# Attention by 64-token windows: scores of 160 columns, values moved to partitions 0 to 79 by DMA, an unsplit output product

**Profiler page.** How to read it: one execution, slowest core, us unless ns; L and a number is a source line. 1 busy time by engine, 2 the same in 40 slices (tenths; PEclk the granted TensorE clock), 3 DMA queues, 4 the chain that set the end, 5 groups by cost and what they waited for, 6 DMA issues and landing times. The chain is left out here.

```text
span 737.9 us, 13032 instructions
## 1 busy us (share of the span) xinstructions
PE 594.8 (81%) x3466; PEld 427.5 (58%) x3466; DVE 492.3 (67%) x1573; ACT 426.1 (58%) x1351; POOL 384.5 (52%) x475
## 2 busy tenths in 40 slices
PE   2415799998779879998899879998897677999980
PEld 2313588877545546655566545665455565788770
DVE  4786455555549998888887898788863483444445
ACT  2142467666337667876688656886665224666650
POOL 4362477775245555565465645546521115777750
PEclk9999899999899999999999999999987779999995
DMA  8311122221234433333233422333200001112115
GB/s 261 98 44 53 34 74 89 87 72 38 81 48 70 70 50 55 56 47 68 44 52 51 72 44 44 59 51 64 45 16 1 15 1 32 52 51 55 52 40 175
DMA packets 34247, 44.44 MB, mean 60 GB/s; under 512 B 6112, under 2 KB 18784, under 8 KB 34176
## 3 DMA queue, kind: packets, MB, share of 16 engines
q0 software_dynamic: 15232, 27.02, 19.9%
q1 hardware_dynamic: 16832, 15.53, 6.9%
q10 hardware_dynamic: 2112, 1.05, 0.5%
HBM read 18.54 MB, written 8.26 MB: 36 GB/s over the span
## 5 line engine op out<-in xcount | busy, mean ns | idle before, releaser
L899 ACT ACTIVATE scratch<-bank,neg_max 128x144 f32<-128x144 f32 x256 | 95.2, 377 | 84.6 <-DVE neg_max L1290 83.8
L824 ACT ACTIVATE hidden<-bank 128x512 f32<-128x512 f32 x110 | 65.7, 598 | 92.6 <-PE bank L422 52.2
L1576 POOL DMA_DIRECT2D hidden<-hidden x84 | 71.6, 1001 | 63.6 <-DVE hidden L1283 62.9
L1554 POOL DMA_INDIRECT y_rows<-values,to_row x78 | 77.7, 996 | 43.8 <-DVE values L1243 25.8
L1547 POOL DMA_INDIRECT values<-x_rows,from_row x78 | 76.5, 981 | 25.2 <-issue 23.9
L1290 DVE TENSOR_REDUCE neg_max<-bank 128x2 f32<-128x288 f32 x128 | 57.9, 452 | 43.7 <-PE bank L637 42.4
L1235 DVE TENSOR_TENSOR h_lo<-bank,h_hi 128x512 fp32r<-128x512 f32 x78 | 53.9, 691 | 43.6 <-ACT h_hi L860 43.5
L584 PE MATMUL bank<-w,h_hi 128*128 x312 | 79.3, 331 | 0.8 <-DVE values L1243 0.8
L644 PE MATMUL bank<-ident,scratch 128*128 128x128 f32 x256 | 52.0, 285 | 33.6 <-ACT probs_t L909 28.5
L1283 DVE TENSOR_TENSOR hidden<-bank,tables 128x512 f32<-128x512 f32 x106 | 71.9, 679 | 9.9 <-DMA scratch<-hidden 5.2
L644 PEld LDWEIGHTS bank<-ident,scratch 128*128 128x128 f32 x256 | 31.8, 143 | 67.5 <-DVE pm_parts L1316 57.2
(11 more groups left out here) (173 smaller groups left out, 1592.4 us busy)
## 6 DMA issues: line engine op xcount, KB each, us to landing
hidden<-hidden POOLq DMA_DIRECT2D x84, 128.0 KB, 3.2
scratch<-hidden POOLq DMA_DIRECT2D x44, 128.0 KB, 3.0
values<-weights SPq DMA_DIRECT2D x18, 256.0 KB, 3.6
onehot_mem<-y_rows SPq DMA_DIRECT2D x20, 128.0 KB, 2.6
scratch<-w_att SPq DMA_DIRECT2D x8, 256.0 KB, 3.1
values<-x_rows,from_row POOLq DMA_INDIRECT x78, 2.5
y_rows<-values,to_row POOLq DMA_INDIRECT x78, 2.3
x_sb<-x SPq DMA_DIRECT2D x4, 256.0 KB, 4.6
```

Source lines behind the costliest of these rows:

```text
L824: nc.scalar.activation(hidden[:, u % SR, :], bank[at][:], ACT.Silu).then_inc(hid_silu, 1)
L899: nc.scalar.activation(probs[s % PR][:, h * KEYS:(h + 1) * KEYS], bank[2 + s % 2][:, h * KEYS:(h + 1) * KEYS], ACT.Exp, bias=neg_max[:, s ...
L1554: nc.gpsimd.indirect_dma_start(out=y_rows[f], in_=y_block[n % YR], in_offset=None, out_offset=bass.IndirectOffsetOnAxis(ap=to_row[:, b:b + ...
L1576: nc.gpsimd.dma_start(out[to_rows], crossing[j][from_rows], accum_op=ALU.add).then_inc(crossed[j], 16)
```

**Starting point.**

| what | value |
|---|---|
| time, median of 3 runs | 737.58 us (736.26 to 738.4) |
| profiled execution: own time / span | 739.75 / 737.9 us |
| TensorE matmul busy (PE) | 594.8 us, 81% |
| VectorE (DVE) | 492.3 us, 67% |
| ScalarE (ACT) | 426.1 us, 58% |
| GpSimd (POOL) | 384.5 us, 52% |
| mean granted TensorE clock | 0.942 |
| DMA moved | 44.44 MB in 34,247 packets |

**Computes.**

```python
x = seq                                        # 8 x 256 tokens of 128 channels, float32
x = x + 0.5 * ffn(layernorm(x))                # shared MLP + 2 of 8 experts, hidden 512
x = x + attn(layernorm(x))
x = x + 0.5 * ffn(layernorm(x))

def attn(seq):                                 # 16 heads of 64, windows of SEG = 64 tokens, p = 16
    x = seq * rsqrt(mean(seq * seq) + eps) * g_norm
    q, k, v = split_heads(split(x @ W_qkv))
    q, k = q * cos + rotate_half(q) * sin, k * cos + rotate_half(k) * sin
    q, k, v = map(seg_fold, (q, k, v))         # each window by itself
    k, v = concat(pm[0], k), concat(pm[1], v)  # 16 persistent keys and values per head
    scores = where((j < p) | (j - p <= i), q @ k.T * dh ** -0.5, -1e30)
    return softmax(scores) @ v @ W_out         # back to 8 x 256 tokens
```

**Patch.** The score tile is made per window: k of each window with its 16 persistent keys, per head 80 columns, two heads side by side; two products with 64 stationary columns write the two halves of the partitions. The rotation's accumulating DMA exchanges neighbouring channels instead of halves of the partitions. Two DMAs on SyncE's queue copy k to the diagonal tile. Values are projected by quarters of the heads (256 columns), copied to a staged tile and moved by DMA so that each window's 64 rows lie on partitions 0 to 63, with the persistent values on 64 to 79. W_out is kept unsplit. Keys are projected before queries, each of the projections and values has one PSUM bank. Two copies by GpSimd are placed after the first gathers, and an expert's output row goes to 2 x token + choice, so a token's two rows are neighbours.

```diff
-KEYS = P + PM
+KEYS = SEG + PM
+QUARTERS, QCOLS, QSLOTS = HP // 2, 4 * DH, 2 * NT
-Q_AT, K_AT, V_AT, OUT_AT, ATT_BLOCKS = 0, 2, 4, 6, 8
+Q_AT, K_AT, V_AT, ATT_BLOCKS = 0, 2, 4, 6
-W_LAG = O_LAG + 3
+W_LAG = O_LAG + 1
...
 bring_back (SyncE)
-    rows = y_rows[f][...].rearrange("(t k p) d -> p t k d", t=NT, k=TOPK)
+    rows = y_rows[f][...].rearrange("(t p k) d -> p t (k d)", t=NT, k=TOPK)
...
+def spread_keys(hp):   (SyncE; the GpSimd function of that name is gone)
+    sp.wait_ge(crossed[0], 32 * (hp + 1))
+    wait(sp, s_made, NT * (hp - KR + 1))
+    for h in range(2):
+        rows = slice(h * DH, (h + 1) * DH)
+        sp.dma_start(k_diag[hp % KR][rows, :, h * KEYS:h * KEYS + SEG],
+                     k_sum[hp % 2][rows].rearrange("p (w k) -> p w k", w=WINDOWS)).then_inc(k_spread[hp % KR], 16)
+def move_values(u):   (SyncE)
+    quarter, t = divmod(u, NT)
+    sp.wait_ge(v_copied, u + 1)
+    if t == 0:
...
+        sp.dma_start(v_ring[SEG:KEYS, quarter % 2], pm_v[...].broadcast_to(...)).then_inc(pmv_landed[quarter % 2], 16)
+    for w in range(2):
+        sp.dma_start(v_ring[0:SEG, quarter % 2, 2 * t + w, :],
+                     v_staged[w * SEG:(w + 1) * SEG, t, :]).then_inc(v_moved[t], 16)
...
 values_unit (TensorE)
-    split3(side[:], ..., wa_hi[:, cols], wa_lo[:, cols], True, True).then_inc(side_made, 1)      # 512 columns
+    wait(pe, v_copied, u)
+    split3(bank[1][:, 0:QCOLS], ..., wa_hi[:, cols], wa_lo[:, cols], True, True).then_inc(v_made, 1)
 project (TensorE)
-    wait(pe, rot_mul, w - 1)
+    wait(pe, rot_mul, w)
-    at = (Q_AT, K_AT)[j] * N + hp * P
-    split3(bank[w % 2][:], ...)
+    at = (K_AT, Q_AT)[j] * N + hp * P
+    split3(bank[0][:], ...)
 scores (TensorE)
-    nc.tensor.matmul(out, q_rot[hp % 3][:, p * P:(p + 1) * P], k_diag[hp % 2][:, p], start=False, stop=True)
+    for w in range(2):
+        last = nc.tensor.matmul(out[w * SEG:(w + 1) * SEG, :],
+                                q_rot[hp % QR][:, p * P + w * SEG:p * P + (w + 1) * SEG],
+                                k_diag[hp % KR][:, 2 * p + w, :], start=False, stop=True, skip_group_check=True)
 transpose (TensorE)
     for h in range(2):
-        nc.tensor.transpose(bank[4][:, h * P:(h + 1) * P], probs[s % PR][:, OWN[h]:OWN[h] + P], ident[:])
-    nc.tensor.transpose(bank[4][0:6 * PM, 2 * P:3 * P], pm_parts[:, s % 2, :].bitcast(F32), ident[:])
+        last = nc.tensor.transpose(bank[4][0:KEYS, h * P:(h + 1) * P], probs[s % PR][:, h * KEYS:(h + 1) * KEYS], ident[:])
 weigh_values (TensorE)
-    for h in range(2):
-        last = nc.tensor.matmul(bank[5][h * DH:(h + 1) * DH, p * P:(p + 1) * P],
-                                values[:, p, head], probs_t[:, s % 2, h * P:(h + 1) * P], ...)
-    if p == NT - 1:
-        last = nc.tensor.matmul(bank[5][:], pmv_sb[:, hp, :], pm_t[hp % 2][:], ...)
+    for w in range(2):
+        for h in range(2):
+            last = nc.tensor.matmul(bank[5][h * DH:(h + 1) * DH, p * P + w * SEG:p * P + (w + 1) * SEG],
+                                    v_ring[:, quarter % 2, 2 * p + w, head],
+                                    probs_t[0:KEYS, s % 2, h * P + w * SEG:h * P + (w + 1) * SEG], ...)
 times_w_out (TensorE)
-    split3(bank[6][:], wa_hi[:, cols], wa_lo[:, cols], h_hi[:, OUTPUT_SLOT[n % 2], :], h_lo[:, OUTPUT_SLOT[n % 2], :], ...)
+    nc.tensor.matmul(bank[6][:], wo[:, hp, :], outputs[n % 2], start=hp == 0, stop=hp == HP - 1)
...
 copy_transposed (ScalarE)
-    nc.scalar.activation(pm_t[hp % 2][:, p * P:(p + 1) * P], bank[4][0:6 * PM, 2 * P:3 * P], ACT.Copy)
-    nc.scalar.activation(probs_t[:, s % 2, :], bank[4][:, 0:2 * P], ACT.Copy)
+    nc.scalar.activation(probs_t[0:KEYS, s % 2, :], bank[4][0:KEYS, 0:2 * P], ACT.Copy)
-def normalise_second(s)   (ScalarE, gone)
 normalise (VectorE)
-    nc.vector.tensor_scalar(part, part, row_inv[:, s % 4, 0:1], None, ALU.mult)
+    nc.vector.tensor_tensor(rows, rows, row_inv[:, s % 4, :].unsqueeze(2).broadcast_to([P, 2, KEYS]), ALU.mult)
-def persistent_hi(s), persistent_lo(s), output_low(n)   (VectorE, gone)
-def output_hi(n)   (GpSimd, gone)
...
 blocks (GpSimd)
     for b in range(AHEAD):
+        if f == 0 and b in POOL_HI:
+            shared_hi(0, 0, b)
         gather(f, b)
 cross (GpSimd)
-    for half in range(2):
-        from_rows, to_rows = (slice(h * DH, (h + 1) * DH) for h in (half, 1 - half))
+    for odd in range(2):
+        from_rows, to_rows = slice(odd, P, 2), slice(1 - odd, P, 2)
```

More of the change, by code:

```diff
@@ L49 @@
 ACT_HI, POOL_HI = (0, 3), (1, 2)
+QR, KR = 3, 2
 SR, HR, YR, GR, PR = 4, 3, 4, 8, 3
@@ L154, with macaron @@
         SIDE += [("P", a - 1)]
-    if a + 1 < GROUPS:
-        SIDE += [("V", a + 1, 0, t) for t in range(NT)]
 SIDE += [("fin", 3), ("T", 3), ("L", 3), ("shared", 1, 0), ("P", 3), ("shared", 1, 1), ("shared", 1, 2), ("shared", 1, 3)]
-def macaron(nc, x_in, weights, w_att, gate_w, g_norm, pm_k, pm_v, rotary, consts_in, x_out):
+def macaron(nc, x_in, weights, w_att, w_out, gate_w, g_norm, pm_k, pm_v, rotary, consts_in, x_out):
     ctx = ExitStack()
@@ L177, in macaron @@
         values = sb("values", [P, NT, HEADS * DH])
-        k_diag = [sb(f"k_diag{i}", [P, NT, 2 * KEYS]) for i in range(2)]
+        wo = sb("wo", [P, HP, P])
+        k_mem = sb("k_mem", [P, KR * WINDOWS * 2 * KEYS])
+        k_diag = [k_mem[:, i * WINDOWS * 2 * KEYS:(i + 1) * WINDOWS * 2 * KEYS].rearrange("p (w k) -> p w k", w=WINDOWS)
+                  for i in range(KR)]
         hidden = sb("hidden", [P, SR, N])
@@ L181, in macaron @@
         h_lo = sb("h_lo", [P, HR, N], F32R)
-        scratch = sb("scratch", [P, 2 * N + PR * 2 * KEYS])
-        q_rot = [scratch[:, 0:N], scratch[:, N:2 * N], hidden[:, 3, :]]
-        k_sum = hidden[:, 2, :]
+        scratch = sb("scratch", [P, 3 * N])
+        q_rot = [scratch[:, 0:N], scratch[:, N:2 * N], sb("q_rot", [P, N])[:]]
+        k_sum = [hidden[:, 2 + i, :] for i in range(2)]
         crossing = [hidden[:, i, :] for i in range(2)]
@@ L253, in macaron @@
         codes = [table_of(BLOCKS) for _ in range(4)]
+        v_ring = values[0:KEYS].rearrange("p t c -> p (t c)").rearrange("p (i w c) -> p i w c", i=2, w=WINDOWS)
         flat = values[:].rearrange("p t c -> p (t c)")
@@ L299, in macaron @@
         passed = sem("passed")
-        v_copied, proj_made, rot_mul, k_ready = sem("v_copied"), sem("proj_made"), sem("rot_mul"), sem("k_ready")
+        v_moved = [sem(f"v_moved{t}") for t in range(NT)]
+        pmv_landed = [sem(f"pmv_landed{i}") for i in range(2)]
+        v_made, v_copied, proj_made, rot_mul, k_ready = sem("v_made"), sem("v_copied"), sem("proj_made"), sem("rot_mul"), sem("k_ready")
+        k_spread = [sem(f"k_spread{i}") for i in range(KR)]
         crossed = [sem(f"crossed{i}") for i in range(2)]
[L302 to L306, removed]
+        s_made, max_ready, exp_done, inv_ready, p_ready = (
+            sem("s_made"), sem("max_ready"), sem("exp_done"), sem("inv_ready"), sem("p_ready"))
+        t_made, t_copied, av_done, o_raw, wout_done, yatt_copied = (
+            sem("t_made"), sem("t_copied"), sem("av_done"), sem("o_raw"), sem("wout_done"), sem("yatt_copied"))
         def wait(eng, s, value):
@@ L403, in _, with spread_keys @@
                 bring_back(0, g)
[L404 to L408, removed]
+            def spread_keys(hp):
+                sp.wait_ge(crossed[0], 32 * (hp + 1))
[4 more added lines that the diff above has]
+                                 k_sum[hp % 2][rows].rearrange("p (w k) -> p w k", w=WINDOWS)).then_inc(k_spread[hp % KR], 16)
@@ new lines, in _ @@
+            sp.wait_ge(consts_dve, 2)
+            for hp in range(LEAD // 2):
+                spread_keys(hp)
+            for t in range(NT):
+                move_values(t)
+            for s in range(ALL):
+                a, at = divmod(s, PAIRS)
+                hp = s // NT + LEAD // 2
+                if s % NT == NT - 1 and hp < HP * GROUPS:
+                    spread_keys(hp)
+                if s % QSLOTS == NT and s // QSLOTS + 1 < QUARTERS * GROUPS:
+                    for t in range(NT):
+                        move_values((s // QSLOTS + 1) * NT + t)
+                if s == COMBINE[1].stop:
+                    sp.wait_ge(combined, NT * 2)
+                    bring_back(0, 3)
+                if a and at == ROUTE["T"]:
+                    store_rows(a - 1)
@@ L409, in _ @@
+            store_rows(3)
             rows_landed(1)
@@ L606, in blocks, with values_unit @@
                 block_down(f, BLOCKS - 1)
-            def values_unit(a, half, t):
-                begin_side("V", a, half, t)
-                cols = slice((V_AT + half) * N, (V_AT + half + 1) * N)
+            def values_unit(u):
+                quarter, t = divmod(u, NT)
+                a, quarter = divmod(quarter, QUARTERS)
+                if quarter == 0 and t == 0:
+                    pe.wait_ge(norm_lo_ready, NORMS.index(("a", a)) + 1)
+                wait(pe, v_copied, u)
```

(88 more changed lines are left out.)

163 lines of the change are left out of this document (65 added, 98 removed).

**After the run.** New time over old: 0.9416, so faster.

The changed kernel takes 694.24 us (median of four runs, 692.98 to 700.98) against 737.99 us before: a ratio of 0.9416, 95% interval 0.938 to 0.9451, 43 us less. The prediction was 719 us with a range from 695; the direction was right, the size was not, and the engine that it took for the bound was not the bound.

The account below looks back on a forecast made before the run. Attention was taken as bound by TensorE, first of three nearly full engines: 0.18 us idle time won less 0.05 is 0.13 us per slot, 17 us in 128 slots, plus 2 us at the end; 737.6 - 19 is about 719 us, range 695 to 746.

Parts of the forecast that it names:

- TensorE's stream "stays level or grows": Attention slots: one transpose fewer, about 0.11 us, against dearer values; TensorE's own work level or up some 0.05 us per slot.
- The values: Values projection in attention: 64 units of 3 x 0.21 us instead of 32 add 20 us, 0.16 us per slot.
- The feared doubling at the weighing: Weighing values in attention: twice the instructions; forecast near 0.44 us, but as much as 0.16 us more in the slower case.
- The idle time: TensorE in attention: about 0.28 us idle per slot, mostly ended by ScalarE's copy of transposed probabilities; about 0.18 us won.
- Taking TensorE as the first of three: Attention loop: three nearly full engines, TensorE leading with 297.6 of 333 us busy, so only idle time is won.
- The shorter end of attention: End of attention: output product two slots earlier and without split, giving 2 us more.
- Gathers and paired rows: Gathers and paired rows, counted beside the attention terms: under 1 us gained.
- The way to the other side: Attention: TensorE's doubled instructions and keys and values awaiting a second DMA, 0.1 us more per slot, about 750 us; slower 0.26.

Follow-up runs that it names:

- all loads light: The kernel before without four VectorE and ScalarE passes, TensorE's third transpose and persistent product; W_out unsplit, mask and scores of 160 columns: 681.86 us.

**Why the prediction was wrong.**

**The main cause** of the 43 us is that the engines beside TensorE had less to do per slot of the attention loop (VectorE 1.66 us instead of 2.24, ScalarE 1.38 instead of 1.89, GpSimd 1.06 instead of 1.51, from 300 to 460 us); in the kernel before, TensorE, though busy 90% of the time, waited for them. Runs with TensorE's own time per slot (its time without labelled idle time) long or short show it. The kernel before takes 737.99 us at 2.38 us of own time. With TensorE's third transpose and persistent product left out it has 2.26 us, and the time stayed at 739.01 us (ratio 1.0, 0.996 to 1.0039). The changed kernel with a like load put back on TensorE has 2.38 us again, and takes 709.80 us; without it, 2.22 us and 694.24. So about 31 us came with TensorE's own time no shorter than before (27 us of them in the slots, 2.631 to 2.421 us each), and 12 us from its shorter own time, which counted only once the other engines were lighter. A further run agrees: the kernel before, with the other engines' passes made as light as the change makes them, but TensorE's scores kept at 288 columns, and keys, values and GpSimd's key copies left as they were, took 694.27 us.

No single part does it: dropping the extra passes of VectorE and ScalarE alone gave 11 us, the unsplit output product alone 9 us, those passes and TensorE's third transpose and persistent product together 17 us. Putting the four passes back into the changed kernel gave 702.45 us, 8 us in its slots. A step of 30 us, from 724.09 to 694.27 us, came when the readers of the score tile went from 288 to 160 columns and VectorE's and GpSimd's output passes went too; how it splits between the maximum, the exponentials, the normalising pass and the output passes was not separated. Nor is it shown that VectorE leads. Its load is the largest of the three, but of its 32.7 us of idle time between 300 and 500 us in the kernel before, 28.7 us was ended by TensorE's scores. A chain of handovers, from scores to maximum, exponentials, normalising pass and transposes, in which each engine waits for the one ahead of it, would fit as well as a full VectorE, and no run tells the two apart.

**TensorE's stream "stays level or grows".** This step failed. It was taken to grow by 0.05 us per slot; its own time fell from 2.38 to 2.22. The values were the wrong term: I took 0.21 us for one product from products of eight columns at 42 us, which gave 64 units x 3 x 0.21 us and 20 us more. That row stands right behind 5.0 us in which TensorE did nothing, and there these products ran at half their later pace. The same products in the attention stretch, at a granted clock of 1.00, start 0.11 us apart:

The timeline of TensorE in the kernel before, from 341 us: start us, length us.

```profile
342.06 0.25 PE L421 MATMUL bank<-gate_lo,norm_hi 128*128 128x8 f32 x1
342.17 0.25 PE L422 MATMUL bank<-gate_hi,norm_lo 128*128 128x8 f32 x1
342.28 0.25 PE L420 MATMUL bank<-gate_hi,norm_hi 128*128 128x8 f32 x1
```

The Trainium skill, "TensorE: Matmul & The Clock Gate", section "LDWEIGHTS (loading the stationary operand)", gives a weight load as its columns divided by 1.2, in ns, which is 107 ns for 128; these rows agree. In a values unit of the changed kernel the later two of three products of 256 columns start 0.12 us apart, and the first takes 0.22:

```profile
359.90 0.39 PE L466 MATMUL bank<-wa_hi,norm_hi 128*128 128x256 f32 x1
360.12 0.28 PE L467 MATMUL bank<-wa_lo,norm_hi 128*128 128x256 f32 x1
360.24 0.28 PE L468 MATMUL bank<-wa_hi,norm_lo 128*128 128x256 f32 x1
360.36 0.38 PE L700 MATMUL bank<-ident,scratch 128*80 128x128 f32 x2
```

Twice the units at half the price: 0.21 us per slot before and after. The feared doubling at the weighing did not come either: eight short products take 0.39 us where four took 0.37. What the prediction had no term for, TensorE's mask and scores, grew from 0.54 to 0.62 us, though the tile went from 288 to 160 columns: there are two products now instead of one.

**The idle time.** The prediction gave TensorE 0.28 us of idle time per slot, ended mostly by ScalarE's copy, and let the change win 0.18 of it. Over the whole loop 0.16 us went (0.26 to 0.10), so the size is close. But an idle row shows what is left over after the engines have fallen into step, not what the loop would gain if one of them got faster: the slot lost 0.31 us (2.631 to 2.318). Nor does that row name the engine that held TensorE. Between 300 and 460 us 14 waits of the transposes' products, 14.1 us, are put down to ScalarE's copy; in the same 14 stretches their weight load waited 20.0 us for VectorE's last pass, which ended only some 0.14 us before that copy.

**Taking TensorE as the first of three.** This is the step that failed first. The engine with the highest busy share was taken for the bound, so that work taken off the others could win no more than TensorE's idle time. That work itself was sized well: VectorE was to fall from 2.2 to 1.6 us per slot and fell from 2.24 to 1.66, ScalarE from 1.9 to 1.3 and fell from 1.89 to 1.38. But it was given no price of its own. Shortening TensorE's own time by 0.12 us per slot gave nothing in the old kernel; in the changed kernel, lengthening it by 0.16 gave 709.80 us, about 12 us more than 694.24 by the ratios. The share was the same kind of number in both; only the second was a bound.

**The ends.** The shorter end of attention was put at 2 us; from the last slot's start to the end of the run it is 5 us less (186.1 to 181.0), at a higher granted clock (0.91 for 0.76 ahead of the expert blocks), which I had not counted. Gathers and paired rows were put at under 1 us. The traces give no gain at either place: the first expert block's product starts at 78.21 us instead of 76.72, with GpSimd's copy of a hidden chunk now behind a gather (69.89 instead of 68.11 us), and the closing 13 us hold 9.93 us of VectorE's 32 sums in both kernels. Neither was run alone.

**The way to the other side**, keys and values that wait for a second DMA, did not occur: waits of TensorE for moved values come to 0.2 us in 180 us, its score products, which read the moved keys, have no idle time there, and the DMA share rose from 0.34 to 0.65.

What stays open is how much the changed kernel owes to GpSimd's key copies being gone. Leaving them out gained 15 us in the old structure with all loads light, TensorE's scores too (681.86 to 666.43 us), but the changed kernel's TensorE is 97% busy, and putting them back into it was not tried. That the 694.27 us of the run that kept them equal the time of the change, which has not got them, is therefore in part chance.

**What to carry to other kernels.**

In a loop whose busiest engines stand at 70 to 90%, the busiest need not be the bound. Its idle rows don't settle it, and the waits of its weight loads and of its products lie over each other, so they are not to be added. Leave some of its work out and time the kernel: here 0.12 us per slot less gave nothing. Then take work off the others, and put work back on the first to see when the bound has moved. A narrower tile can take work off every engine that reads it, though not off the one that writes it, if that needs more products (0.54 to 0.62 us here). Take a price from rows of the stretch where it will be paid, not from one behind an idle gap.

**What the runs showed of the hardware.**

GpSimd's copies slow VectorE's passes. In the kernel before, the same normalising pass took 0.28 to 0.29 us in the 55 slots where no GpSimd instruction ran beside it, and up to 1.48 us while GpSimd wrote keys; two of them, timeline from 396 us:

```profile
397.90 0.29 DVE L1300 TENSOR_SCALAR scratch<-scratch,row_inv 128x144 f32<-128x144 f32 x1
...
400.16 1.98 POOL L1582 TENSOR_SCALAR k_diag<-hidden,kept 128x512 f32<-128x512 f32 x2
...
400.82 0.80 DVE L1300 TENSOR_SCALAR scratch<-scratch,row_inv 128x144 f32<-128x144 f32 x1
```

In the kernel with all loads light, with GpSimd's two key copies left out, the pass over 160 columns fell from 0.388 to 0.321 us on average and x_hat's from 0.459 to 0.358. The Trainium skill, "SBUF — State Buffer", section "SBUF: two separate sides", says that GpSimd and VectorE share a pair of ports, and that a GpSimd instruction, or a VectorE instruction that runs in a two-port mode or has two inputs in SBUF (this last only against a GpSimd instruction that reads SBUF), holds the pair for its whole length while the other waits. The longer passes fit that; that a lock is what lengthens them, no run here shows.

In the kernel before, at 42 us and after 5.0 us without a product, TensorE's products of eight columns took 0.35 us at a distance of 0.21, in attention 0.25 at 0.11. The granted clock of the first stretch is not on record: the trace's clock records start at 65.1 us, and an earlier stretch reads 1.00 only for want of one. Where the clock is on record, the pace goes with it. The stretch from 358.7 us, at 0.50 (the level of 1.2 GHz), and its products of 512 columns, 0.42 us apart and 0.63 long:

```profile
358.70:361.90 3.20, 3.20 (x12) 2.15 (x12) 1.30 (x4) 0.84 (x5) 2.73 (x5) 0.50 0.54 82
```

```profile
360.17 0.63 PE L421 MATMUL bank<-norm_lo,wa_hi 128*128 128x512 f32 x1
360.59 0.63 PE L422 MATMUL bank<-norm_hi,wa_lo 128*128 128x512 f32 x1
```

The same two at 1.00 (the level of 2.4 GHz), 0.23 us apart and 0.39 to 0.40 long:

```profile
339.69 0.39 PE L421 MATMUL bank<-norm_lo,wa_hi 128*128 128x512 f32 x1
339.92 0.40 PE L422 MATMUL bank<-norm_hi,wa_lo 128*128 128x512 f32 x1
```

So the products at 42 us, twice as far apart as later, look like products at the lower level; that is inferred from their pace.
